# Running the first steps of a kernel's fourth stage between the last steps of its third

### What is the reference?

```python
h = jnp.maximum(_layernorm(x), 0.0); x = x + attention(h, adj)             # first: 8 heads
h = jnp.maximum(_layernorm(x), 0.0); x = x + neighbour_sums(h, adj)        # second
h = jnp.maximum(_layernorm(x), 0.0); x = x + gat_heads_ffn_norm(h, adj)    # third
h = jnp.maximum(_layernorm(x), 0.0)                                        # fourth:
hw = h @ W                                       # 256 -> 128
e = leaky_relu(hw @ a[0] + (hw @ a[1]).T, 0.2) - 1e9 * (1 - adj)
x = x + concat([softmax(e) @ hw, hw], -1)
```

### What does the change do?

The fourth stage's first 21 steps, -2 to 18, are issued inside the bodies of steps 33, 34 and 35 of the third stage: `step2` of every engine gets seven places, between its operations, and `last_stage_step` issues at place p of step 33 + i the fourth stage's step 7i + p - 2, all that `step3` issues for this engine in that step. GpSimd's three first places stand ahead of the normalisation of y, its last four behind the rest. After the third stage, the fourth goes on from step 19 (`begun`). Since the two stages now run at once, the fourth gets score buffers of its own: `t4` and `p4T` lie in `whs`, which the third stage's heads no longer need by then, and `negtop4`, `sum4` and `rsum4_c` are new; `t3` and `sum3` shrink to one buffer. The wait for all of x at the stage's start is dropped; instead VectorE waits, ahead of each group's moments, for x of that group.

```diff
-def run_steps(eng, groups, step, turn=2, deepest=3):
-    first = (deepest + turn) // turn * turn
-    for t in range(-2, first):
+def run_steps(eng, groups, step, turn=2, deepest=3, begun=-2):
+    first = (max(deepest, begun - 1) + turn) // turn * turn
+    for t in range(begun, first):
...
+PLACES = 7
+DRAINING = 3
+def last_stage_step(at, place, step):
+    i = at.t - at.groups - 1 if isinstance(at.t, int) else -1
+    if i >= 0:
+        t = i * PLACES + place - 2
+        step(Step(t, t % 4, at.groups))
+LAST_BEGUN = PLACES * DRAINING - 2
...
+        t4 = stage4[:, 2560:2560 + 2 * G * N].rearrange("p (a c n) -> p a c n", a=2, c=G)
+        p4T = stage4[:, 3072:3072 + G * N].rearrange("p (c n) -> p c n", c=G)
...
+            if k == 3:
+                dve.wait_ge(pre[2].x, g + 1)
...
                 if o2:
                     low_head(3, go)
+                last_stage_step(at, 0, step3)
                 if f:
                     dve.wait_ge(f_full, g + 1)
...
                     nc.vector.tensor_reduce(negtop[:, :], t3[:, 0], AX.X, ALU.max, negate=True).then_inc(top3, 1)
+                last_stage_step(at, 1, step3)
                 if m:
                     elu_head(0)
...
-            if PHASES > 3:
-                dve.wait_ge(pre[2].x, NG)
-                run_steps(dve, NG, step3, 4)
+            dve.wait_ge(pre[1].x, NG)
+            run_steps(dve, NG, step2, deepest=4)
+            run_steps(dve, NG, step3, 4, begun=LAST_BEGUN)
...
                 if l:
                     attend_last()
+                last_stage_step(at, 4, step3)
                 if m:
                     head(2)
...
                 if l:
                     first_ffn()
+                last_stage_step(at, 5, step3)
                 if o2:
                     out_product(3)
+                last_stage_step(at, 6, step3)
```

More of the change, by code:

```diff
@@ L153, in build_program @@
         wh2 = sb("wh2", [N, 2, G, D + 2])
-        t3 = sb("t3", [N, 2, G, N])
+        t3 = sb("t3", [N, 1, G, N])
+        negtop4 = sb("negtop4", [N, G])
+        sum4 = sb("sum4", [N, 2, G])
+        rsum4_c = sb("rsum4_c", [N, G])
         negtop = sb("negtop", [N, G])
-        sum3 = sb("sum3", [N, 2, G])
+        sum3 = sb("sum3", [N, 1, G])
         rsum3 = sb("rsum3", [N, G])
@@ L490, in step2 @@
                     there, g, p = at.group(4)
+                    for k in range(3):
+                        last_stage_step(at, k, step3)
                     if there:
@@ L497, in step2, with step3 @@
                     pre_pool(pool, 2, at)
+                    for k in range(3, PLACES):
+                        last_stage_step(at, k, step3)
+                def step3(at):
+                    pre_pool(pool, 3, at)
                 run_steps(pool, NG, step2, deepest=4)
-            if PHASES > 3:
-                pool.wait_ge(pre[2].x, NG)
-                run_steps(pool, NG, lambda at: pre_pool(pool, 3, at), 4)
+                run_steps(pool, NG, step3, 4, begun=LAST_BEGUN)
         @block.vector
@@ L866, in step3 @@
                         xs = x_all[:, bass.ds(ge * G + c, 1), 0:F3].rearrange("p a d -> p (a d)")
-                        last = nc.vector.scalar_tensor_tensor(xs, bank[4][:, c * F3:(c + 1) * F3], rsum3[:, c:c + 1], xs, ALU.mult, ALU.add)
+                        last = nc.vector.scalar_tensor_tensor(xs, bank[4][:, c * F3:(c + 1) * F3], rsum4_c[:, c:c + 1], xs, ALU.mult, ALU.add)
                     last.then_inc(pre[3].x, 1)
@@ L1126, in step3 @@
                     for c in range(G):
-                        last = nc.scalar.activation(t3[:, pm, c, :], bank[2][:, c * N:(c + 1) * N], ACT.Identity,
+                        last = nc.scalar.activation(t4[:, pm, c, :], bank[2][:, c * N:(c + 1) * N], ACT.Identity,
                                                     bias=h3[:, at.quarter(1), c, F3:F3 + 1])
@@ L1133, in step3 @@
                         act.wait_ge(at4_full, gl)
-                    nc.scalar.copy(p3T[:, :, :], bank[3][:, 0:G * N].rearrange("p (c n) -> p c n", c=G)).then_inc(pT4_ready, 1)
+                    nc.scalar.copy(p4T[:, :, :], bank[3][:, 0:G * N].rearrange("p (c n) -> p c n", c=G)).then_inc(pT4_ready, 1)
                 if f:
@@ L1148, in step3 @@
                     for c in range(G):
-                        last = nc.scalar.activation(t3[:, pm, c, :], t3[:, pm, c, :], ACT.Exp, bias=negtop[:, c:c + 1],
-                                                    accum_out=sum3[:, pm, c:c + 1])
+                        last = nc.scalar.activation(t4[:, pm, c, :], t4[:, pm, c, :], ACT.Exp, bias=negtop4[:, c:c + 1],
+                                                    accum_out=sum4[:, pm, c:c + 1])
                     last.then_inc(exp4, 1)
-            if PHASES > 3:
-                act.wait_ge(pre[2].x, NG)
-                run_steps(act, NG, step3, 4)
+            act.wait_ge(pre[1].x, NG)
+            run_steps(act, NG, step2, deepest=4)
+            run_steps(act, NG, step3, 4, begun=LAST_BEGUN)
         @block.tensor
@@ L1482, in step2 @@
                     out_product(0)
+                last_stage_step(at, 1, step3)
                 if o2:
                     out_product(1)
+                last_stage_step(at, 2, step3)
                 if l:
                     probs_last()
+                last_stage_step(at, 3, step3)
                 if f:
@@ L1524, in step3 @@
                     for c in range(G):
-                        last = nc.tensor.transpose(bank[3][:, c * N:(c + 1) * N], t3[:, pl, c, :], ident)
+                        last = nc.tensor.transpose(bank[3][:, c * N:(c + 1) * N], t4[:, pl, c, :], ident)
                     last.then_inc(pT4_full, 1)
@@ L1540, in step3 @@
                     for c in range(G):
-                        last = nc.tensor.matmul(bank[4][:, c * F3:(c + 1) * F3], p3T[:, c, :], h3[:, at.quarter(2), c, 0:F3], start=True, stop=True)
+                        last = nc.tensor.matmul(bank[4][:, c * F3:(c + 1) * F3], p4T[:, c, :], h3[:, at.quarter(2), c, 0:F3], start=True, stop=True)
                     last.then_inc(at4_full, 1)
@@ L1547, in step3 @@
                     transpose_group(bank[0], h[:, pn]).then_inc(hT3_full, 1)
-            if PHASES > 3:
-                pe.wait_ge(pre[2].x, NG)
-                run_steps(pe, NG, step3, 4)
+            pe.wait_ge(pre[1].x, NG)
+            pe.wait_ge(late_setup, LATE_DONE)
+            run_steps(pe, NG, step2, deepest=4)
+            run_steps(pe, NG, step3, 4, begun=LAST_BEGUN)
 def shape_constants():
```

29 lines of the change are left out of this document (14 added, 15 removed).

### Where does the old version spend its time?

One profiled execution on the slowest core, in us unless ns is written; L12 is line 12 of the kernel. 1 busy time (PEld: TensorE's weight loads), 2 busy tenths in 40 slices (PEclk: granted clock), 3 DMA queues, 4 the chain that ended last, 5 costly groups with the idle time before them and its releaser, 6 DMA issues.

```text
span 1555.4 us, 36699 instructions
## 1 busy us (share of the span) xinstructions
PE 1402.9 (90%) x11709; PEld 1253.6 (81%) x11709; DVE 1260.4 (81%) x3006; ACT 1021.1 (66%) x3243; POOL 364.0 (23%) x683
## 2 busy tenths in 40 slices
PE   5789999999969997899999999999999999966776
PEld 4668888888859996689889889889898898955554
DVE  4877777777647775889999999999999999955887
ACT  3557888887745553777667667667667667624776
POOL 1122222222115663212212212112112111102332
PEclk8889999999978998999999999999999999986999
DMA  7500000000000000000000000000000000000112
GB/s 240 153 2 0 0 0 0 0 0 0 1 1 1 0 0 0 1 1 2 1 0 0 0 0 0 0 0 0 0 0 0 0 0 1 1 1 14 68 61 75
DMA packets 23745, 24.23 MB, mean 16 GB/s; under 512 B 1936, under 2 KB 23056, under 8 KB 23568
## 3 DMA queue, kind: packets, MB, share of 16 engines
q1 hardware_dynamic: 23696, 23.61, 4.9%
HBM read 15.21 MB, written 8.39 MB: 15 GB/s over the span
## 4 chain that ended last, share of the span: by engine, by line
PE 60%; DVE 16%; ACT 15%; issue 7%; DVEq 1%; POOL 1%; ACTq 0%; DMA 0%; SPq 0%; POOLq 0%
PE bank L1360 11%; ACT probs L907 9%; PE bank L1386 9%; PE bank L1373 7%; PE bank L1177 3%; PE bank L1447 3%; PE bank L1270 2%; PE bank L1261 2%; PE bank L1248 2%; PE bank L1436 2%; PE bank L1302 2%; PE bank L1314 2%; PE bank L1316 2%; PE bank L1315 2%; DVE negtop L629 2%
## 5 line engine op out<-in xcount | busy, mean ns | idle before, releaser
L907 ACT ACTIVATE probs<-bank,negtop 128x128 f32<-128x128 f32 x512 | 185.6, 414 | 47.6 <-DVE negtop L632 47.5
L280 POOL TENSOR_TENSOR var_eps<-mv,eps_tile 128x2 f32<-128x2 f32 x128 | 48.5, 379 | 560.2 <-DVE mv L268 560.2
L296 ACT ACTIVATE h<-x_all,shift,rstd 128x256 f32 (+1 forms) x256 | 139.8, 596 | 29.5 <-POOL shift L286 29.5
L1386 PE MATMUL bank<-wout_hi,headsT_hi 128*128 128x258 f32 x512 | 150.9, 295 | 0.0
L493 POOL TENSOR_TENSOR var_y<-mv_y,eps_tile 128x2 f32<-128x2 f32 x32 | 16.6, 518 | 570.9 <-DVE mv_y L775 570.9
L1386 PE MATMUL bank<-wout_lo,headsT_hi 128*128 128x258 f32 x512 | 144.5, 282 | 0.0
L1386 PE MATMUL bank<-wout_hi,headsT_lo 128*128 128x258 f32 x512 | 144.3, 282 | 0.0
L1373 PE MATMUL bank<-probsT,whs 128*128 128x128 f32 x1024 | 136.2, 276 | 0.0
L907 ACT ACTIVATION_READ_ACCUMULATOR probs<-bank,negtop 128x1 f32 x512 | 129.5, 253 | 0.0
L1373 PEld LDWEIGHTS bank<-probsT,whs 128*128 128x128 f32 x1024 | 124.5, 192 | 0.5
L1360 PE MATMUL bank<-wh_hi,hT_hi 128*128 128x512 f32 x256 | 107.3, 419 | 2.0 <-ACT probs L1009 1.4
(11 more groups left out here) (231 smaller groups left out, 4651.8 us busy)
## 6 DMA issues: line engine op xcount, KB each, us to landing
x_all<-in_x SPq DMA_DIRECT2D x32, 256.0 KB, 2.8
out_x<-x_all SPq DMA_DIRECT2D x32, 256.0 KB, 2.1
wh<-in_L_gnn_W_heads SPq DMA_DIRECT2D x2, 512.0 KB, 7.6
a_heads<-in_L_gnn_a_heads SPq DMA_DIRECT2D x1, 1024.0 KB, 10.5
wout<-in_L_gnn_W_out SPq DMA_DIRECT2D x1, 1024.0 KB, 11.6
raw<-in_L_gnn_W SPq DMA_DIRECT2D x1, 512.0 KB, 5.4
ffn<-in_L_gnn_w SPq DMA_DIRECT2D x2, 256.0 KB, 7.8
consts<-in_shape_consts SPq DMA_DIRECT2D x1, 322.5 KB, 2.8
```

What stands on the lines that cost most here:

```text
L280: nc.gpsimd.tensor_tensor(var_eps[:, p, :], mv[:, p, :, 1], eps_tile[:, :], ALU.add).then_inc(s.norm, 1)
L296: last = nc.scalar.activation(h[:, p, c, :], x_all[:, bass.ds(g * G + c, 1), :].rearrange("p a d -> p (a d)"), ACT.Relu, bias=shift[:, p, ...
L907: last = nc.scalar.activation(probs[:, r, i, :], bank[4 + r][:, i * N:(i + 1) * N], ACT.Exp, bias=negtop0[:, r, i:i + 1], scale=float(DH) ...
L1386: last = nc.tensor.matmul(bank[5 + c][:, 0:D + 2], src[:, i, o, c, :], w[:, k, :], start=(k == 0 and src is headsT_hi and w is wout_hi), s ...
```

### How fast was the old version?

| | |
|---|---|
| time, median of 3 runs | 1557.47 us (1556.51 to 1558.09) |
| the profiled execution: time, span | 1557.43 us, 1555.4 us |
| mean granted clock of TensorE | 0.96 |
| busy: PE, PE's weight loads, VectorE, ScalarE, GpSimd | 90%, 81%, 81%, 66%, 23% |
| chain that ended last | PE 60%, VectorE 16%, ScalarE 15%, issue 7% |

### Did it help?

New time over old: 0.9903, so faster.

| | before | after |
|---|---|---|
| time, median | 1556.99 us (1554.97 to 1558.09, 4 runs) | 1542.26 us (1537.33 to 1545.00, 4 runs) |
| profiled execution: time, span | 1557.43, 1555.4 us | 1545.00, 1543.2 us |
| mean granted clock of TensorE | 0.960 | 0.965 |

The ratio is 0.9903, with a 95% interval from 0.9875 to 0.9932: 14.7 us less, where 13.2 was forecast. A second set of six runs gave 0.9901 (0.9883 to 0.9918). The time of the changed kernel varies more from run to run than that of before, and the profiled execution is the slowest of its four.

The account below looks back on a forecast made before the run. Bound: where stages three and four meet, a chain round PE, ScalarE and VectorE, each waiting, with the clock falling. 129.1 us become 113.2, 15.9 less; minus 2.7 for one fall, 13.2: 1557.4 to 1544 us, range 1534 to 1553.

Parts of the forecast that it names:

- 113.2 + 2.7: Step 33's residual to step 18's transposes: 113.2 us at full clock, plus 2.7 for one clock fall; before, 129.1.
- Rival 4: Moved steps block on data of stage three, nothing gained, 1557 us; chance 0.05 together with mixtures near no change.
- place behind outT_lo: Place 5 of step 34: PE sits through VectorE's chain to outT_lo, then does twelve matmuls; 8.3 us.
- one fall: In the stretch of steps 33 to 35, one clock fall with two slow places costs 2.7 us.
- the four longest: PE's idle stretches: step 33's place 1 (2.7 us) and last (3.3), step 34's place 5 (3.05) and last (3.7).
- The price: Each clock fall makes two places slow, at 5.43 us instead of 4.06, 1.37 us more per place.
- rival 2: Clock stays up and waits overlap better than walked: no fall gives 1541.5 us, with more overlap 1536; below 1538, chance 0.13.
- Rival 1: Clock falls at every long idle stretch: three falls, 8.2 us, give 1549.7; four give 1552; chance 0.12.
- Rival 3: Clock falls in step 33 and stays low, so the kernel gets slower, 1576 us; above 1561, chance 0.08.
- The gain stands or falls with the clock.: Some 6.9 us of the gap replaced are slow-clock steps of stage four; the full-clock gain is 15.9 us.
- five slow first steps: Stage four's steps at 1409 to 1431 us take 5.43 us against 4.06 at full clock, some 6.9 in all.
- What I costed at nothing: VectorE's added wait on its own x of stage three, written steps before: no cost.

Follow-up runs that it names:

- experiment 2: Changed kernel's buffers and dropped waits without moved steps, against the kernel before: 0.9969; waits put back: 0.9971; tiles back in their old places instead: 1.0004.
- first trace: Profiled execution of the changed kernel's first four runs, 1545.00 us, the slowest of the four; its stretch takes 117.5 us.
- second trace: Trace of the unaltered changed kernel, timed again: median 1541.89 us, 0.9901 of the kernel before; its stretch takes 114.3 us.
- that full-clock kernel: The kernel before plus filler matmuls in PE's waits of step 34 and around the fourth stage's start, no moved step: 1546.28 us, 0.9941 of before.
- experiment 1: Against the kernel before: places in steps 33 and 34 only, 0.9889; in step 35 only, 0.9961; changed kernel timed again, 0.9901.

### Why the prediction held, point by point

**The mechanism.** That the whole effect lies between step 33's residual and step 18's transposes held but for two small parts: the loop ahead of it is 1.7 to 1.9 us shorter (the places of the tiles, experiment 2), and behind it 0.9 us are lost in both traces, in which a fall at step 18's transposes reaches beyond them. The stretch was forecast at 113.2 + 2.7 = 115.9 us and measured at 117.5 and 114.3. Moved statistics do not wait for x: VectorE's L276 stands without an idle time in front of it at 1431.43, and so it does at the other places in both traces. Rival 4 falls with that.

**The places.** Step 33: 38.0 forecast, 38.5 and 36.3 measured; step 34: 42.3 against 43.8 and 42.7; step 35: 32.9 against 35.3 twice. Between the ends of PE's transposes the places of step 34 last 7.7, 4.3, 6.3, 4.1, 4.3, 9.5 and 7.4 us, forecast 7.5, 4.8, 5.6, 4.5, 4.8, 8.3 and 6.9: the sizes are right within 0.7 but for the place behind outT_lo, which lies in a half-clock stretch (the first matmul behind outT_lo takes 0.58 us, in the earlier trace rows 0.39). Step 35 was too short by 2.4: its fourth place took 5.6 in place of 4.4, at half clock (1462 to 1466), and its first and last 0.6 more each.

**The clock.** The count was the mis-sized term: one fall forecast, seven in the first trace. The waits were walked well: the four longest were forecast at 2.7, 3.3, 3.05 and 3.7 us and last 2.30, 2.94, 3.03 and 3.44. What failed is my criterion for the falls, the longest idle stretch against 1.63 us without and 3.26 with a fall. Two of the falls follow stretches of 1.45 and 1.81 us, while 2.30 us in both traces and 2.94 in the second are followed by none. What decides it instead stays open. The price was too high as well: I had two slow places of 1.37 us for a fall, and the two that only the first trace has cost 1.6 us each.

That the sum came out near all the same, 4.3 and 1.1 us above the 113.2 at full clock where I had 2.7, is in part luck. In the second trace step 33 and the places 0, 1, 3 and 4 of step 34, which have next to no half clock, took 3.8 us less than walked, and step 34's other three places and step 35, which hold the falls, 4.8 us more: a walk that was too slow at full clock and a clock that fell too often nearly cancel. So rival 2's better overlap was there in part, but the falls took it back. Rival 1 had the many falls, but tied them to long idle stretches and at 8.2 us priced them too high. The Trainium skill's page "TensorE: Matmul & The Clock Gate", section "HAM oscillation — how this bites in real kernels", has a clock that goes up and down between bursts of matmuls, and this trace agrees in kind, though its falls also follow idle stretches as short as 1.45 and 1.81 us. Rival 3, a clock that stays low, was not seen in either trace.

**"The gain stands or falls with the clock."** For the kernel before, the price of the low clock is shown: at full clock it is 9.3 us faster with nothing moved. I had put 6.9 us of the gap on five slow first steps; there are four (1409.78 to 1431.56), and they hold 5.6. The rest is 2.4 us in step 34 (15.10 in place of 17.51) and 1.3 between step 35's residual and the first transposes. Against that full-clock kernel the changed one takes 2.4 and 5.6 us less in the stretch (117.5 and 114.3 against 119.9), with some 26 and 19 us of it still at half clock. How much of the 14.7 us is a PE that keeps working and how much the overlap of the two stages isn't separated: no run has the moved steps at full clock throughout.

**What I costed at nothing.** The waits and the separate buffers are worth nothing as I said: 1.0004 with the tiles in place. The step that failed is that I looked at them as synchronisation alone. They also move every later tile, which by itself gives 4.9 us; in the changed kernel 1.7 to 1.9 of these are certain (its loop takes 563.6 to 563.8 us in place of 565.5), while the sooner clock behind the drain has no place left there. Without them the forecast 13.2 stands against some 13.

### What carries over to other kernels?

Where two stages meet, read the granted clock with the idle time: much of what a drain costs can lie in the slow steps behind it, and a few fillers, sized by what one really takes, measure that part before anything is moved. When steps of two chains share in-order queues, place each moved part ahead of the long wait of the other chain on every engine; here such an order, with the falls of the clock that went with it, was worth another 9.6 us (0.9901 to 0.9839 of 1555). And an edit that only resizes a tile can change the speed of instructions that it doesn't touch, so time it alone.

### What did the hardware show that I had not expected?

The places of the tiles can change the time of a matmul: the same 128x256 product took 276 to 278 ns or 281 to 283 ns at full clock, with nothing but its tiles' places different (experiment 2). Which operand it is, and which places are good, no run here shows. The Trainium skill's page "Advanced Engine Details and Errata", section "SBUF Cachelines", speaks of lines of 16 bytes and of full speed while accesses hit the same line; whether that is the cause stays untested.

A full-clock stretch is lost and regained within a few microseconds: 0.99 at 1378 to 1380, 0.50 behind it, 1.00 again from 1384; and the same program has a fall in one trace and none at that place in the next (experiment 1). And a fp32 128x128 filler is two records of 0.12 us, so that 54 of them were 108 and kept PE 14.6 us, part of it at half clock.
